# Writing out TensorE's last turn and moving both Gram matrices of it ahead of the older turn's layers

## The chip, the cores and the metric

One core of a Trainium2 chip. The metric is the device time of one execution in microseconds (us), the median of a few runs. One further execution was taken with the hardware profiler.

## The reference, cut to what matters

A recommendation model's forward pass over 2048 samples. For each sample, 26 embedding vectors of 128 numbers are looked up and stacked with the dense vector; all pairs of the 27 vectors are multiplied (a Gram matrix per sample), and the upper triangle feeds three dense layers.

```python
combined = concatenate([dense[:, None, :], e], axis=1)        # 2048 x 27 x 128
interactions = einsum('bfd,bgd->bfg', combined, combined)      # 27 x 27 per sample
z = concatenate([dense, interactions[:, iu0, iu1]], axis=1)    # 128 + 351
h = concatenate([z, dense], axis=1)                            # 607
h = maximum(h @ W_top1 + b_top1, 0)                            # 607 -> 512
h = maximum(h @ W_top2 + b_top2, 0)                            # 512 -> 256
y = h @ W_top3                                                 # 256 -> 1
```

## The kernel before, in words

The batch is cut into 8 turns of 256 samples, numbered 0 to 7, and each turn into two halves of 128. Every engine has its own program; they meet at semaphores. Turn t does its lookups and Gram matrices while the dense layers of turn t-1 run; the layers of turn 7 follow alone at the end.

**Getting the vectors.** Ten tables are looked up on TensorE (`look_up`, L274 to L287): VectorE makes a one-hot matrix (`make_onehot`, L428) and TensorE multiplies it with the table, split into a high and a low part (L285, L286). The other 16 vectors are gathered by GpSimd with indirect DMAs (L267) and transposed on TensorE (L299) in packs of four, four packs to a half. The moves of the transposed packs into `vecT` are ScalarE's (L537) for packs 0 and 2 and VectorE's (L435) for packs 1 and 3 of the second half. `transpose` for pack 2 waits for the move of pack 0, that for pack 3 for the move of pack 1.

**The Gram matrices.** `gram` (L313 to L320) is 256 matmul records to a half; `gram_ready_to_go` (L302) makes TensorE wait for the packs' moves and, for the second half, for the first half's results to have left PSUM. ScalarE (L546) and VectorE (L409) each move four pieces of the result to `gsb`, two when the first 128 matmuls are done (`gram_ready`) and two when all are.

**The spread.** Nine small DMAs to a half (`spread_triple`, L171 to L176, the DMA at L174) bring the triangle from `gsb` to `terms`. SyncE issues them in order, half 0 and then half 1, each half after both movers are done (`spread`, L194). In turn 7 SyncE issues five of the second half's nine, and ScalarE the other four.

**The layers.** `high_terms` (L551, ScalarE) and `low_terms` (L457, VectorE) split `terms` in two; the first layer (`layer1`, L322 to L340; matmuls L334, L335, L339) has four chunks, the second (`layer2`, L346) two, the third (`layer3`, L354) is one result. Their two PSUM banks alternate, so chunk c of `layer1` waits until ScalarE's `relu1` (L555) has emptied chunk c-2. `relu2` is L560; `store_y` (L563 to L569) moves the result (L567) and sends it out. `high_terms` of turn 7 stands behind `store_y` of turn 6 in ScalarE's program.

**The order.** Turn 0 is written out in TensorE's program. Turns 1 to 7 are one loop (L380), whose body has the first chunk of the older turn's `layer1` ahead of the first half's Gram matrices, and the other three, the second half's transposes and `layer2` between the two halves' Gram matrices, and `layer3` last. The older turn is turn-1. ScalarE and VectorE have turns 1 to 6 as a loop and turn 7 written out (`one_turn(TURNS - 1, False)`).

Of the kernel before, what the change touches and what calls it, by code (L numbers as in the profile page):

```python
# [7 lines left out]
TURNS = 8  # L8
# [19 lines left out]
PACKS = -(-GATHERS // PACK)  # L28
# [14 lines left out]
CHUNKS1, CHUNKS2 = HIDDEN1 // P, HIDDEN2 // P  # L43
# [8 lines left out]
def build(nc, dense_t, gather_ids, lookup_ids, gather_tables, lookup_tables, w_terms, b1, w2, b2, w3, out):  # L52
# [4 lines left out]
    with ExitStack() as ctx:  # L57
# [6 lines left out]
        def sem(name):  # L64
            return ctx.enter_context(nc.semaphore(name))
# [55 lines left out]
        scalar_gram = sem("scalar_gram")  # L121
# [49 lines left out]
        def spread_triple(queue, b, t):  # L171

            flat = "p j s -> p (j s)"
            queue.dma_start(terms[OFFSET[t]:OFFSET[t] + HEIGHT[t], b, 0:COLS, :].rearrange(flat),  # L174
                            gsb[ROWS * b:ROWS * b + HEIGHT[t], COLS * t:COLS * (t + 1), :].rearrange(flat))\
                 .then_inc(spread_in[b], 16)  # L176
# [96 lines left out]
        def _(pe):  # L273
# [28 lines left out]
            def gram_ready_to_go(turn, b):  # L302

                for k in range(max(0, PACKS - 3), PACKS):
                    pe.wait_ge(*pack_moved(turn, b, k))
                if b == 0:
                    pe.wait_ge(lookup_moved, turn * LOOKUPS + LOOKUPS)
                    pe.wait_ge(dense_moved, turn + 1)
                else:
                    pe.wait_ge(scalar_gram, turn * 2 + 1)  # L310
                    pe.wait_ge(vector_gram, turn * 2 + 1)

            def gram(b):  # L313
                for h in range(2):
                    for g in range(GROUP):
                        for q in range(QUADS):
                            at = b * P + ROWS * q + GROUP * h + g
                            last = pe.matmul(psG[ROWS * q:ROWS * q + VECTORS, h, g * VECTORS:(g + 1) * VECTORS],  # L318
                                             vecT[:, at, :], vecT[:, at, :], start=True, stop=True)
                    last.then_inc(gram_ready, 1)  # L320

            def layer1(m, c):  # L322
                if c == 0:
                    pe.wait_ge(high_ready, m * 2 + 2)

                    pe.wait_ge(mlp_moved, m * STEPS)
                    pe.wait_ge(item_low, ITEMS)
                    pe.wait_ge(constants_in, 16 * 4)
                elif c >= 2:
                    pe.wait_ge(mlp_moved, m * STEPS + c - 1)  # L330
                w = slice(c * P, (c + 1) * P)
                o = psM[c % 2][:, 0:SPAN]
                for j in range(TERMS):
                    pe.matmul(o, w1_high[:, j, w], terms_high[:, :, j, :], start=j == 0, stop=False)  # L334
                    pe.matmul(o, w1_low[:, j, w], terms_high[:, :, j, :], start=False, stop=False)  # L335
                if c == 0:
                    pe.wait_ge(low_ready, m * 2 + 2)
                for j in range(TERMS):
                    last = pe.matmul(o, w1_high[:, j, w], terms_low[:, :, j, :], start=False, stop=j == TERMS - 1)  # L339
                last.then_inc(mlp_ready, 1)  # L340

            def layer2(m, c, chunks):

                pe.wait_ge(mlp_moved, m * STEPS + max(chunks[-1] + 1, CHUNKS1 - 1 + c))
                for k in chunks:
                    last = pe.matmul(psM[c % 2][:, 0:SPAN], w2s[:, k, c * P:(c + 1) * P], h1[:, k, :],  # L346
                                     start=k == 0, stop=k == CHUNKS1 - 1)
                if chunks[-1] == CHUNKS1 - 1:
                    last.then_inc(mlp_ready, 1)
# [10 lines left out]
            def lookups_and_packs(turn, first=False):  # L360
                for u in range(MID):
                    look_up(turn, u, first)
                transpose(turn, 0, 0, first)
                transpose(turn, 0, 1, first)
                look_up(turn, MID, first)
                for k in range(2, PACKS):
                    transpose(turn, 0, k)
                for u in range(MID + 1, LOOKUPS):
                    look_up(turn, u, first)
# [7 lines left out]
            gram(1)  # L377

            FIRST, SECOND = range(CHUNKS1 // 2), range(CHUNKS1 // 2, CHUNKS1)
            with pe.Fori(1, TURNS) as turn:  # L380
                lookups_and_packs(turn)
                layer1(turn - 1, 0)
                gram_ready_to_go(turn, 0)
                gram(0)
                for c in range(1, CHUNKS1):
                    layer1(turn - 1, c)
                transpose(turn, 1, 0)
                transpose(turn, 1, 1)
                layer2(turn - 1, 0, FIRST)
                for k in range(2, PACKS):  # L390
                    transpose(turn, 1, k)
                layer2(turn - 1, 0, SECOND)
                layer2(turn - 1, 1, range(CHUNKS1))
                gram_ready_to_go(turn, 1)
                gram(1)
                layer3(turn - 1)

            last_turn = TURNS - 1
            for c in range(CHUNKS1):
                layer1(last_turn, c)  # L400
            pe.wait_ge(mlp_moved, last_turn * STEPS + CHUNKS1)
# [97 lines left out]
        def _(act):  # L499
# [39 lines left out]
            def gram(turn, b, first=False):  # L539
                if not first:  # L540

                    act.wait_ge(spread_in[b], turn * SPREAD)
                for h in range(2):
                    act.wait_ge(gram_ready, turn * 4 + 2 * b + h + 1)
                    for q in (0, 1):
                        last = move_gram(lambda to, of: act.activation(to, of, ACT.Copy), b, h, q)  # L546
                last.then_inc(scalar_gram, 1)
# [5 lines left out]
            def relu1(m, c):  # L553
                act.wait_ge(mlp_ready, m * STEPS + c + 1)
                act.activation(h1[:, c, :], psM[c % 2][:, 0:SPAN], ACT.Relu, bias=b1s[:, c:c + 1])\  # L555
                   .then_inc(mlp_moved, 1)

            def relu2(m, c):
                act.wait_ge(mlp_ready, m * STEPS + CHUNKS1 + c + 1)
                act.activation(h2[:, c, :], psM[c % 2][:, 0:SPAN], ACT.Relu, bias=b2s[:, c:c + 1])\  # L560
                   .then_inc(mlp_moved, 1)

            def store_y(m):  # L563
                act.wait_ge(mlp_ready, m * STEPS + STEPS)

                act.wait_ge(y_stored, m * 16 + 16)
                act.activation(y[:, :], psM[0][0:1, 0:SPAN], ACT.Copy).then_inc(mlp_moved, 1)  # L567
                act.wait_ge(mlp_moved, m * STEPS + STEPS)
                act.dma_start(out[:, bass.ds(m * SPAN, SPAN)], y[:, :]).then_inc(y_stored, 16)  # L569
# [37 lines left out]
            def one_turn(turn, more):  # L607
                for u in range(MID):
                    move_lookup(turn, u)
                    if u % 2 == 0 and 3 <= u // 2 + 2 < COUPLES:  # L610
                        spread_ids(turn, u // 2 + 2)
                high_terms(turn - 1, 0)
                high_terms(turn - 1, 1)
                pack(turn, 0, 0)
                pack(turn, 0, 1)
                move_lookup(turn, MID)
                if more:
                    spread_ids(turn + 1, 1)
                for k in range(2, PACKS):
                    pack(turn, 0, k)  # L620
                for u in range(MID + 1, LOOKUPS):
                    move_lookup(turn, u)
                    if u == MID + 1:
                        move_dense(turn)
                        if more:
                            spread_ids(turn + 1, 0)
                relu1(turn - 1, 0)
                gram(turn, 0)
                for c in range(1, CHUNKS1):
                    relu1(turn - 1, c)  # L630
                for k in S_PACKS[1]:
                    pack(turn, 1, k)
                if more:
                    spread_ids(turn + 1, 2)
                relu2(turn - 1, 0)
                relu2(turn - 1, 1)
                gram(turn, 1)
                store_y(turn - 1)
                if not more:
                    act.wait_ge(vector_gram, turn * 2 + 2)  # L640
                    for t in range(SP_TRIPLES, TRIPLES):
                        spread_triple(act, 1, t)

            with act.Fori(1, TURNS - 1) as turn:
                one_turn(turn, True)
            one_turn(TURNS - 1, False)
            last_turn = TURNS - 1
# [60 lines left out]
```

## Time and profile before

| | |
|---|---|
| median of 3 runs | 385.1 us (384.9 to 387.53) |
| the profiled execution | 385.19 us |
| its span, first to last instruction | 383.4 us |
| around the span | 1.79 us |
| mean granted TensorE clock | 0.96 |

How to read it: times in the rows are microseconds from the start of the span. PE is TensorE's matmuls, PEld its weight loads, DVE VectorE, ACT ScalarE, POOL GpSimd, SP SyncE; a q behind the name is the engine's sequencer, which issues DMAs. "issue" is time in which an engine waited for nothing that the profile shows.

### The profile page before, as it was taken

The page shows a single profiled execution, that of the slowest core. Times are in us where ns is not written, and L with a number is a line of the kernel's source. Part 1 is how long each engine was busy: PE and PEld are TensorE (multiplying, and loading weights), DVE is VectorE, ACT ScalarE, POOL GpSimd, SP SyncE. Part 2 cuts the span into 40 slices and gives each one's busy share as a digit, 9 for nine tenths or more (in the row PEclk, how much of TensorE's full clock was granted, in tenths as well). Part 3 has the DMA queues.
Part 4 walks back from the last instruction along what each step waited for, and adds up shares of the span by engine and source line. Part 5 has one row for each costly group of instructions (what it writes and reads, how often), then busy time and mean ns, then how long its engine had stood idle before and what let it go on. Part 6 is the DMA issues. An engine that isn't in the chain of part 4 may idle for free.

```text
span 383.4 us, 14123 instructions
## 1 busy us (share of the span) xinstructions
PE 337.1 (88%) x6176; PEld 312.0 (81%) x6176; DVE 251.8 (66%) x191; ACT 187.9 (49%) x327; POOL 252.1 (66%) x263
## 2 busy tenths in 40 slices
PE   0758758798999998999989999999999999999667
PEld 0758647798979987898979997998889997999465
DVE  2989773997439792797539792897379763963310
ACT  2466433366344743466434743475345643465322
POOL 2878877777777777777777777777777777700000
PEclk9969988899899999999999999999999999999959
DMA  6982533225233423234233433334233523210000
GB/s 245 396 243 70 166 126 104 74 81 151 62 97 101 112 89 84 80 90 144 64 90 99 117 82 103 83 93 122 68 96 90 147 58 94 75 27 9 21 13 0
DMA packets 22819, 38.96 MB, mean 102 GB/s; under 512 B 6920, under 2 KB 11664, under 8 KB 22800
## 3 DMA queue, kind: packets, MB, share of 16 engines
q1 hardware_dynamic: 14316, 21.24, 17.3%
q0 software_dynamic: 8192, 16.79, 16.6%
q10 hardware_dynamic: 292, 0.67, 0.5%
q8 instruction: 12, 0.20, 0.2%
q14 instruction: 7, 0.06, 0.0%
HBM read 35.52 MB, written 0.01 MB: 93 GB/s over the span
## 4 chain that ended last, share of the span: by engine, by line
PE 79%; issue 6%; DVE 5%; DMA 4%; ACT 2%; SPq 2%; ACTq 1%
PE psT L285 18%; PE psT L286 17%; PE psG L318 15%; PE psM L346 7%; PE psM L334 5%; PE psM L335 4%; PE psM L339 4%; DMA ids<-lookup_ids 4%; PE psT L299 4%; PE psG L299 3%; DVE onehot L428 3%; PE psM L354 2%; DVE table_low L453 1%; SPq L169 1%; ACT gsb L546 1%
## 5 line engine op out<-in xcount | busy, mean ns | idle before, releaser
L267 POOL DMA_INDIRECT rows<-tbl,idx x256 | 251.3, 982 | 83.9 <-issue 76.5
L428 DVE TENSOR_TENSOR onehot<-psI,row_number 128x2048 fp32r<-128x2048 f32 x80 | 178.6, 2282 | 36.2 <-ACT psI L509 22.1
L285 PE MATMUL psT<-onehot,table_high 128*128 128x256 f32 x640 | 162.7, 293 | 20.8 <-DVE table_low L453 12.3
L286 PE MATMUL psT<-onehot,table_low 128*128 128x256 f32 x640 | 159.7, 289 | 0.0
L285 PEld LDWEIGHTS psT<-onehot,table_high 128*128 128x128 f32 x640 | 126.7, 198 | 24.8 <-issue 18.1
L286 PEld LDWEIGHTS psT<-onehot,table_low 128*128 128x128 f32 x640 | 126.9, 198 | 0.0
L527 ACT ACTIVATE vecT<-psT 128x256 f32<-128x256 f32 x80 | 55.6, 698 | 67.3 <-PE psT L286 64.9
L318 PE MATMUL psG<-vecT 128*27 128x27 f32 x4096 | 59.3, 195 | 15.8 <-issue 8.4
L409 DVE COPY gsb<-psG 27x432 f32<-27x432 f32 x64 | 38.8, 606 | 51.0 <-PE psG L318 45.5
L318 PEld LDWEIGHTS psG<-vecT 128*27 128x27 f32 x4096 | 48.3, 105 | 28.8 <-issue 25.4
L546 ACT ACTIVATE gsb<-psG 27x432 f32<-27x432 f32 x64 | 33.3, 521 | 54.7 <-PE psG L318 49.4
L334 PE MATMUL psM<-terms_high,w_high 128*128 128x256 f32 x128 | 35.5, 306 | 6.8 <-ACT terms_high L551 6.8
L335 PE MATMUL psM<-terms_high,w_low 128*128 128x256 f32 x128 | 34.3, 297 | 0.0
L509 ACT ACTIVATE psI<-ids 128x512 f32<-128x512 int32 x40 | 27.3, 683 | 11.8 <-DMA ids<-lookup_ids 11.7
L334 PEld LDWEIGHTS psM<-terms_high,w_high 128*128 128x128 f32 x128 | 26.6, 208 | 7.6 <-ACT terms_high L551 7.3
L346 PE MATMUL psM<-h,w2s 128*128 128x256 f32 x128 | 30.2, 380 | 0.7 <-ACT h L555 0.7
L555 ACT ACTIVATE h<-psM,b1s 128x256 f32<-128x256 f32 x32 | 15.2, 474 | 27.5 <-PE psM L339 27.4
L335 PEld LDWEIGHTS psM<-terms_high,w_low 128*128 128x128 f32 x128 | 26.5, 207 | 0.0
L346 PEld LDWEIGHTS psM<-h,w2s 128*128 128x128 f32 x128 | 23.1, 190 | 3.4 <-ACT h L555 0.8
L435 DVE COPY vecT<-psT 128x512 f32<-128x512 f32 x16 | 11.1, 692 | 21.2 <-PE psT L299 21.2
L339 PE MATMUL psM<-terms_low,w_high 128*128 128x256 f32 x128 | 21.8, 295 | 0.0
L537 ACT ACTIVATE vecT<-psG 128x512 f32<-128x512 f32 x32 | 19.8, 692 | 0.0
(28 smaller groups left out, 171.1 us busy)
## 6 DMA issues: line engine op xcount, KB each, us to landing
ids<-lookup_ids SPq DMA_DIRECT2D x40, 256.0 KB, 3.9
rows<-tbl,idx POOLq DMA_INDIRECT x256
stage<-tbl SPq DMA_DIRECT2D x7, 512.0 KB, 11.0
stage<-w_terms SPq DMA_DIRECT2D x5, 256.0 KB, 2.7
gsb<-tbl SPq DMA_DIRECT2D x2, 512.0 KB, 7.5
terms<-dense_t SPq DMA_DIRECT2D x8, 128.0 KB, 2.5
terms<-gsb SPq DMA_DIRECT2D x15, 39.0 KB
terms<-gsb SPq DMA_DIRECT2D x15, 36.0 KB
```

The costliest lines, as they stand in the source:

```text
L267: pool.indirect_dma_start(out=rows[b][:, s, :], out_offset=None, in_=table, in_offset=bass.IndirectOffsetOnAxis(ap=idx[:, 2 * turn + b, s: ...
L285: pe.matmul(o, table_high[u][:, k, :], hot, start=k == 0, stop=False)
L286: last = pe.matmul(o, table_low[u][:, k, :], hot, start=False, stop=k == BLOCKS - 1)
L318: last = pe.matmul(psG[ROWS * q:ROWS * q + VECTORS, h, g * VECTORS:(g + 1) * VECTORS], vecT[:, at, :], vecT[:, at, :], start=True, stop=True)
L334: pe.matmul(o, w1_high[:, j, w], terms_high[:, :, j, :], start=j == 0, stop=False)
L335: pe.matmul(o, w1_low[:, j, w], terms_high[:, :, j, :], start=False, stop=False)
L339: last = pe.matmul(o, w1_high[:, j, w], terms_low[:, :, j, :], start=False, stop=j == TERMS - 1)
L346: last = pe.matmul(psM[c % 2][:, 0:SPAN], w2s[:, k, c * P:(c + 1) * P], h1[:, k, :], start=k == 0, stop=k == CHUNKS1 - 1)
L409: return move(gsb[ROWS * b:ROWS * b + VECTORS, :, at:at + GROUP], psG[ROWS * q:ROWS * q + VECTORS, h, 0:GROUP * VECTORS] .rearrange("f (g ...
L428: dve.tensor_tensor(onehot[u % HOTS][:, :, :], psI[n][:, u % 2, :].unsqueeze(1).to_broadcast([P, BLOCKS, SPAN]), row_number[:, :].unsqueez ...
L527: act.activation(vecT[:, :, 1 + GATHERS + u], psT[u % 2][:, 0:SPAN], ACT.Copy)\
L546: last = move_gram(lambda to, of: act.activation(to, of, ACT.Copy), b, h, q)
```

## The change

On TensorE the loop ends one turn earlier, and turn 7 is written out behind it in another order: the second half's four packs of transposes and its Gram matrices come right behind the first half's, and chunks 1 to 3 of turn 6's `layer1`, its `layer2` and its `layer3` follow.

On ScalarE, in turn 7 only, `relu1` of chunks 1 to 3 and both `relu2` of turn 6 move behind the four spread DMAs, and `store_y` with them. One wait for ScalarE's own Gram moves is added ahead of those DMAs. In turns 1 to 6 ScalarE's order is as before. The programs of VectorE, SyncE and GpSimd are unchanged.

```diff
-            with pe.Fori(1, TURNS) as turn:
+            with pe.Fori(1, TURNS - 1) as turn:
                 lookups_and_packs(turn)
...
             last_turn = TURNS - 1
+            lookups_and_packs(last_turn)
+            layer1(last_turn - 1, 0)
+            gram_ready_to_go(last_turn, 0)
+            gram(0)
+            for k in range(PACKS):
+                transpose(last_turn, 1, k)
+            gram_ready_to_go(last_turn, 1)
+            gram(1)
+            for c in range(1, CHUNKS1):
+                layer1(last_turn - 1, c)
+            for c in range(CHUNKS2):
+                layer2(last_turn - 1, c, range(CHUNKS1))
+            layer3(last_turn - 1)
             for c in range(CHUNKS1):
                 layer1(last_turn, c)
...
                 gram(turn, 0)
-                for c in range(1, CHUNKS1):
-                    relu1(turn - 1, c)
+                if more:
+                    for c in range(1, CHUNKS1):
+                        relu1(turn - 1, c)
                 for k in S_PACKS[1]:
                     pack(turn, 1, k)
                 if more:
                     spread_ids(turn + 1, 2)
-                relu2(turn - 1, 0)
-                relu2(turn - 1, 1)
+                    relu2(turn - 1, 0)
+                    relu2(turn - 1, 1)
                 gram(turn, 1)
-                store_y(turn - 1)
                 if not more:
+
+                    act.wait_ge(scalar_gram, turn * 2 + 2)
                     act.wait_ge(vector_gram, turn * 2 + 2)
                     for t in range(SP_TRIPLES, TRIPLES):
                         spread_triple(act, 1, t)
+                    for c in range(1, CHUNKS1):
+                        relu1(turn - 1, c)
+                    relu2(turn - 1, 0)
+                    relu2(turn - 1, 1)
+                store_y(turn - 1)
```

## Rows read from the trace of the kernel before

**Rows 1.** The chain that ended last, from 364 us: start, us, what
```profile
364.18 2.37 DMA terms<-gsb
366.58 0.64 ACT terms_high L551
```
**Rows 2.** Timeline of TensorE, turn 7 and the end: start, us, instruction
```profile
345.20 2.36 PE L318 MATMUL psG<-vecT 128*27 128x27 f32 x256
...
350.47 0.28 PE L334 MATMUL psM<-terms_high,w_high 128*128 128x256 f32 x1
...
351.91 1.04 PE L299 MATMUL psT<-ident,rows 128*128 128x128 f32 x8
...
357.20 2.36 PE L318 MATMUL psG<-vecT 128*27 128x27 f32 x256
...
367.26 0.58 PE L334 MATMUL psM<-terms_high,w_high 128*128 128x256 f32 x1 [6.83 <-ACT terms_high L551]
...
369.99 0.41 PE L334 MATMUL psM<-terms_high,w_high 128*128 128x256 f32 x1
...
372.55 0.41 PE L334 MATMUL psM<-terms_high,w_high 128*128 128x256 f32 x1
...
376.58 3.69 PE L346 MATMUL psM<-h,w2s 128*128 128x256 f32 x16 [0.66 <-ACT h L555]
```
**Rows 3.** Timeline of ScalarE, same stretch
```profile
336.84 1.19 ACT L551 ACTIVATE terms_high<-terms 128x512 fp32r<-128x512 f32 x2
...
346.58 2.12 ACT L546 ACTIVATE gsb<-psG 27x432 f32<-27x432 f32 x4 [0.80 <-PE psG L318]
...
352.54 0.67 ACT L537 ACTIVATE vecT<-psT 128x512 f32<-128x512 f32 x1
...
361.13 0.23 ACTq L569 DMA_DIRECT2D y_out<-y  x1
361.40 3.63 ACTq L174 DMA_DIRECT2D terms<-gsb  x4
...
375.96 0.47 ACT L555 ACTIVATE h<-psM,b1s 128x256 f32<-128x256 f32 x1 [0.96 <-PE psM L339]
...
381.47 0.37 ACT L567 ACTIVATE y<-psM 1x256 f32<-1x256 f32 x1 [0.68 <-PE psM L354]
```
**Rows 4.** Timeline of VectorE, same stretch
```profile
346.59 2.46 DVE L409 COPY gsb<-psG 27x432 f32<-27x432 f32 x4 [4.97 <-PE psG L318]
352.98 0.69 DVE L435 COPY vecT<-psT 128x512 f32<-128x512 f32 x1 [3.92 <-PE psT L299]
...
358.60 2.47 DVE L409 COPY gsb<-psG 27x432 f32<-27x432 f32 x4 [3.18 <-PE psG L318]
```
**Rows 5.** The spread DMAs of turn 7 by line: duration min/median/max, first and last start
```profile
L174 SPq DMA_DIRECT2D terms<-gsb x14: 642/727/777, 349.1 to 364.1; - x14
```
**Rows 6.** Timeline of TensorE, Gram matmuls of turns 0 and 1
```profile
45.72 2.73 PE L318 MATMUL psG<-vecT 128*27 128x27 f32 x168 [0.97 <-ACT vecT L527]
52.38 1.31 PE L318 MATMUL psG<-vecT 128*27 128x27 f32 x88 [3.93 <-issue]
...
91.84 3.17 PE L318 MATMUL psG<-vecT 128*27 128x27 f32 x207
96.41 0.63 PE L318 MATMUL psG<-vecT 128*27 128x27 f32 x49 [1.40 <-issue]
...
108.12 3.83 PE L318 MATMUL psG<-vecT 128*27 128x27 f32 x256
```
**Rows 7.** The page's DMA queues: packets, MB, share of 16 engines
```profile
q8 instruction: 12, 0.20, 0.2%
```
**Rows 8.** TensorE by stretch: us, PE busy (count), granted clock, DMA share, GB/s
```profile
96.90:100.20 3.30, 3.30 (x28) 0.50 0.24 65
...
363.20:373.30 10.10, 6.04 (x28) 0.50 0.07 17
344.00:361.00 17.00, 16.44 (x595) 1.00 0.05 13
```

## The prediction

> **What bounds the kernel now.** I read the chain of waits first. Before turn 7 ends it is TensorE almost throughout; then it leaves TensorE, goes through ScalarE's and SyncE's spread DMAs of turn 7's second half, through the landing of the last of them (2.37 us from its issue at 364.18) and through `high_terms` (0.64 us from 366.58), and returns to TensorE for the last turn's layers [rows 1]. The timeline of TensorE shows the price: after turn 6's third layer it stands idle for 6.83 us, until 367.26 [rows 2]. The reader should see what that wait hangs on. The second half's Gram matrices begin at 357.20 and are out at 359.56 [rows 2]; VectorE's moves of them end at 358.60 + 2.47 = 361.07 [rows 4]; ScalarE issues its four DMAs from 361.40 to 365.03 [rows 3]. So the end of the kernel is a chain of latencies behind `gram(1)` of turn 7, and all work ahead of it that could follow it (three chunks of `layer1`, all of `layer2`) lengthens that chain. What stands behind the first layer's start at 367.26 is fixed: 383.4 - 367.26 = 16.1 us, and part of it runs at half clock: 0.50 from 363.2 to 373.3, against 1.00 through 344 to 361 [rows 8]. A chunk of `layer1` takes 372.55 - 369.99 = 2.56 us at 1.2 GHz and 351.91 - 350.47 = 1.44 us at 2.4 GHz [rows 2].
>
> The profiled execution took 385.19 us, 1.79 us more than its span and 0.09 us over the median of 385.1. The sum goes against 385.19.
>
> **What the change adds besides the order: code that runs for the first time.** Of TensorE's matmuls 704 are turn 0's, 772 are the loop's body and 68 are the last layers' (160 + 512 + 32 for lookups, Gram and transposes, and 64 + 4 for the layers). So 1544 are written in the program, 3088 instructions with their weight loads, and there are 12 packets of 0.20 MB on the instruction queue [rows 7]: 257 instructions, or some 128 matmuls, to a packet. I take it that each packet is a block of TensorE's code, and that a block is fetched when the one ahead of it is entered. What supports it is where a Gram sequence stalls with no engine named: behind 168 of 256 matmuls in turn 0 (3.93 us of "issue"), behind 207 in turn 1, the loop's first pass (1.40 us) [rows 6]. Counted through the program these are matmuls 176 + 168 = 344 and 704 + 188 + 207 = 1099, 755 apart, which with some 26 loop and wait instructions is six blocks of 256. In turn 7, the loop's seventh pass, both Gram sequences run through in 2.36 us [rows 2].
> A Gram sequence has 512 instructions, so two block borders, and one whole block of 128 matmuls between them, which takes 1.18 us at turn 7's pace. How long is it from entering a block until the next may start? In turn 1 the border ahead of the stall is at matmul 207 - 128 = 79, that is 91.84 + 79/207 x 3.17 = 93.05; the stall ended at 96.41: 3.36 us. In turn 0 it is matmul 40, 46.37 to 52.38: 6.0 us [rows 6]. The stall to expect is 3.36 - 1.18 = 2.2 us, upper bound 6.0 - 1.18 = 4.8, and lower bound 0, from the second sequence of turn 1, which shows no stall but takes 3.83 us [rows 6]. I take 2.3 us, near the low measured end, because the spread and gather traffic around turn 7's Gram matrices is light (DMA share 0.05 in 344 to 361 [rows 8]). The lookups take 32 instructions in 1.9 us, so a block lasts 15 us there, and the fetch is hidden.
> The Trainium skill, page "Runtime: NRT & Kernel Launch", section "Instruction fetch mechanics", agrees on the block (16 KiB, 256 instructions) and adds that crossing a block border is mostly hidden, and that full unrolling is to be preferred to branches. By that rule the stalls here would be nothing, and this is the first rival below; the 3.93 and 1.40 us of the trace speak against it where code is as dense as a Gram sequence.
>
> **TensorE up to the second Gram matrices.** `gram(0)` starts at 345.20 as before (lookups, transposes and the first chunk are in the same order) and ends at 345.20 + 2.36 + 2.3 = 349.86. VectorE's two moves of its second part take half of 2.46 us, to 351.15 [rows 4]; ScalarE's half of 2.12, to 351.0 [rows 3]. Packs: transposes of 0 and 1 take 0.87 us beside that; the moves of pack 0 (ScalarE, 0.67 us [rows 3]) end at 351.7, of pack 1 (VectorE, 0.69 us [rows 4]) at 351.85; transposes of pack 2 and 3 follow (to 352.15, 352.6), and their moves, the last at 353.45. These moves used to lie beside the layers; now TensorE waits for them, 353.5 - 349.86 - 4 x 0.43 = 1.9 us. `gram(1)` runs 353.5 to 353.5 + 2.36 + 2.3 = 358.15, against 359.56: earlier by only 1.4 us, though 7.9 us of layers were moved behind it.
>
> **The spread.** VectorE's last two moves end at 359.5 (361.07 before). SyncE must first issue the first half's nine. It may begin 2.1 us later than before, at 351.15, and takes 9 x 0.77 = 6.9 us (0.727 us each [rows 5] and the step between), to 358.1, so it is free in time. Then five more beside ScalarE's four, which run 359.55 to 359.55 + 3.63 = 363.2 [rows 3]; the last lands at 359.55 + (364.18 - 361.40) + 2.37 = 364.7, against 366.55. The added wait for ScalarE's own moves costs nothing: they are done when VectorE's are. SyncE's and GpSimd's queues carry nothing new.
>
> **What is queued behind ScalarE's DMAs.** Here the change gives the gain back. `relu1` of chunks 1 to 3, `relu2` and `store_y` of turn 6 stand behind the four DMAs, and `high_terms` of turn 7 behind them all. TensorE does chunks 1 and 2 from 358.15 (done at 361.0 at full clock, 363.3 at half) and cannot start chunk 3 before `relu1(1)` has freed its bank: 363.2 + 0.47 = 363.7. Chunk 3 ends at 365.15, its `relu1` at 365.7 (0.47 us [rows 3]), `layer2` starts at 365.8. From `layer2`'s start to the end of `store_y`'s move the last turn needs 381.47 + 0.37 - 376.58 = 5.26 us [rows 2, 3], so 371.05 here; 0.27 us for the output's DMA issue (361.13 to the next at 361.40 [rows 3]); 1.19 us for both `high_terms` [rows 3]: the last turn's `layer1` starts at 372.55 instead of 367.26. That is 5.3 us later, although `terms` have lain ready since 364.7.
>
> **The clock behind that.** Before, 6.83 us of idleness left the first 6.04 us of layers at 0.50. Four chunks took about 8.7 us, at 2.4 GHz they take 5.76, so 2.9 us could be won. Against that, a stall of 1.40 us inside a Gram sequence was enough for 3.3 us at 0.50 soon after (96.9 to 100.2 [rows 8]), and here TensorE idles 2.7 us ahead of chunk 3 and 1.9 us ahead of the last layers. Bounds 0 and 2.9; I take back 1.3. Half clock in chunks 1 and 2 costs nothing, as it is hidden beside ScalarE's DMAs. The loop's branch that falls away is under 0.5 us, with layers in TensorE's queue beside it: nothing.
>
> **Sum.** +5.3 - 1.3 = +4.0 us: 385.19 + 4.0 = 389.2 us. With the clock's bounds alone 387.6 to 390.5; with the longest stalls (2.5 us more, twice) up to 395.5.
>
> **Rivals.**
> *No stall: the code is there in time.* For it: the second Gram sequence of turn 1 crossed two borders without an idle gap, and the last layers' code before shows none. Against it: rows 6. Then `gram(0)` ends at 347.56, `gram(1)` runs 351.15 to 353.5, VectorE's moves end at 355.0, ScalarE's DMAs at 358.65, 4.5 us ahead of the case above, and the last `layer1` starts at 368.1: +0.85 us, less 0 to 2.9 for the clock. 383.1 to 386.0, middle 384.6 us: not slower. Even then the gain is spent on ScalarE's order. It decides if a first-run Gram sequence takes under about 3 us. Chance 0.28.
> *A fetch on the path at the loop's exit as well.* By the count the loop ends within a few instructions of a block's border (1476 matmuls, 2952 instructions, and the waits). If the first block of turn 7 is not kept through the passes, TensorE waits once for a whole fetch before the first lookup, 3.36 us, and VectorE's one-hots, which wait for TensorE, shift with it: 389.2 + 3.4 = 392.6 us. Against it: the code behind the loop showed no such wait before, though 6.83 us of other waiting could hide it. Chance 0.12.
> *TensorE's idleness alone decides.* If the landing of the spread were still last, as before, the start would be 364.7 + 0.68 = 365.4, or -1.9 us, and with all of the clock -4.8: 380.4 us. Against it: `high_terms` is behind `store_y` in ScalarE's program, and ScalarE works in order. Chance 0.03.
>
> **How the numbers follow.** My forecast has 0.57. About 1% (3.9 us, so above 389.0 or below 381.2) is what a measurement of this kernel can tell from no change. Of my case about two thirds lies above 389.0 (0.38), and all of the exit case (0.12): 0.50 slower. The rest of my case (0.19) and the no-stall rival (0.28) are within 1%: 0.47. Faster by over 1% is 0.03. The range, 384.6 to 392.7, leaves out the lower half of the no-stall case, the last rival and the longest stalls; the forecast's own is 387.6 to 391.5.
>
> **What would show it.** Right: "issue" gaps of some 2 us in both of turn 7's Gram sequences, each 4.7 us long; about 18 packets of instructions instead of 12; the last DMA landing near 365; the first matmul of the last layers released by `high_terms` near 372.5, with `terms` long landed; more than 0.50 of clock in the last 16 us. Wrong: Gram sequences of 2.4 us in turn 7 (the no-stall rival), an idle gap ahead of the first lookup (the exit), a last `layer1` that starts right behind the landing (ScalarE's queue not the bound), or a clock at 0.50 for 6 us as before, which gives 390.5.

## The result, and the profile after

The changed kernel took 392.89 us (median of 4 runs, 391.69 to 394.52) against 385.56 us for the kernel before in the same runs: ratio 1.018, 95% interval 1.013 to 1.024. It is slower, as forecast, but by more than forecast: 389.2 us was the value, and the median stands 0.2 us above the upper end of the range (392.7). By the ratio, on the 385.19 us that the forecast was added to, it is 392.3 us.

The execution that was profiled took 394.52 us with a span of 392.7 us, 9.3 us over the span before. The page, busy time and the instruction queue:

```profile
PE 341.6 (87%) x6176; PEld 314.2 (80%) x6176; DVE 251.8 (64%) x191; ACT 187.7 (48%) x327; POOL 252.2 (64%) x263
...
q8 instruction: 18, 0.29, 0.3%
```

TensorE runs the same 6176 matmuls, but there are 18 instruction packets where there were 12 [rows 7]: six more for 772 more matmuls in the program, 129 to a packet. The timeline of TensorE from turn 7's Gram matrices on:

```profile
348.67 1.80 PE L318 MATMUL psG<-vecT 128*27 128x27 f32 x188
352.72 0.76 PE L318 MATMUL psG<-vecT 128*27 128x27 f32 x68 [2.25 <-issue]
353.41 1.35 PE L299 MATMUL psT<-ident,rows 128*128 128x128 f32 x8
355.42 1.94 PE L299 MATMUL psT<-ident,rows 128*128 128x128 f32 x8 [0.66 <-ACT vecT L551]
358.30 2.33 PE L318 MATMUL psG<-vecT 128*27 128x27 f32 x170 [0.94 <-DVE vecT L449]
362.60 0.91 PE L318 MATMUL psG<-vecT 128*27 128x27 f32 x86 [1.98 <-issue]
...
368.71 0.39 PE L334 MATMUL psM<-terms_high,w_high 128*128 128x256 f32 x1 [2.12 <-ACT h L569]
...
370.97 3.72 PE L346 MATMUL psM<-h,w2s 128*128 128x256 f32 x16 [0.56 <-ACT h L569]
...
377.76 0.41 PE L334 MATMUL psM<-terms_high,w_high 128*128 128x256 f32 x1 [1.92 <-ACT terms_high L565]
...
385.92 3.69 PE L346 MATMUL psM<-h,w2s 128*128 128x256 f32 x16 [0.66 <-ACT h L569]
```

The reader should see two things. Each Gram sequence is broken once, by 2.25 and 1.98 us of "issue", where before each ran through in 2.36 us [rows 2]. And the last layers start 29.1 us behind the first Gram matmul (377.76 - 348.67); before it was 22.1 us (367.26 - 345.20). ScalarE's timeline says what held them (line numbers have moved: L546, L551, L555 and L567 of before are L560, L565, L569 and L581):

```profile
363.57 1.05 ACT L560 ACTIVATE gsb<-psG 27x432 f32<-27x432 f32 x2 [2.28 <-PE psG L318]
364.88 3.25 ACTq L174 DMA_DIRECT2D terms<-gsb  x4
368.18 0.84 ACT L569 ACTIVATE h<-psM,b1s 128x256 f32<-128x256 f32 x2 [3.56 <-issue]
370.44 0.47 ACT L569 ACTIVATE h<-psM,b1s 128x256 f32<-128x256 f32 x1 [1.42 <-PE psM L339]
...
375.88 0.37 ACT L581 ACTIVATE y<-psM 1x256 f32<-1x256 f32 x1 [0.68 <-PE psM L354]
376.28 0.23 ACTq L583 DMA_DIRECT2D y_out<-y  x1
376.56 1.15 ACT L565 ACTIVATE terms_high<-terms 128x512 fp32r<-128x512 f32 x2 [0.31 <-ACT y L581]
```

ScalarE's four DMA issues end at 368.13, `relu1` of chunk 1 starts 0.05 us later, and `high_terms` starts when `store_y` has issued its DMA. It waits for no landing: the chain of waits has no spread DMA's landing in it any more. TensorE by stretch (us, busy and count, granted clock, DMA share, GB/s):

```profile
348.67:358.30 9.63, 5.78 (x273) 0.78 0.03 6
...
378.00:381.00 3.00, 3.00 (x16) 0.50 0.00 0
```

Of the 9.3 us, 3.47 lie ahead of turn 7's first Gram matmul (348.67 against 345.20), in turns whose code and order are the same. The other 5.8 us (392.7 - 348.67 = 44.0 against 38.2) are turn 7's.

### The profile page after: what moved, and what is told of

The parts are those of the page before. It is cut to its first block, busy times and chain, and to the rows that moved or that the text cites. A ratio compares the mean times of both kernels' runs of the same rounds, so it can differ in the third digit from the quotient of the medians.

```text
span 392.7 us, 14109 instructions
## 1 busy us (share of the span) xinstructions
PE 341.6 (87%) x6176; PEld 314.2 (80%) x6176; DVE 251.8 (64%) x191; ACT 187.7 (48%) x327; POOL 252.2 (64%) x263
## 4 chain that ended last, share of the span: by engine, by line
PE 78%; issue 7%; DVE 6%; DMA 4%; ACT 3%; SPq 2%; ACTq 1%
PE psT L285 17%; PE psT L286 17%; PE psG L318 16%; PE psM L346 7%; PE psM L334 4%; PE psM L335 4%; PE psM L339 4%; DMA ids<-lookup_ids 4%; PE psT L299 4%; PE psG L299 3%; DVE onehot L442 3%; PE psM L354 2%; DVE table_low L467 2%; SPq L169 1%; ACTq L174 1%
## 5 line engine op out<-in xcount | busy, mean ns | idle before, releaser
L318 PE MATMUL psG<-vecT 128*27 128x27 f32 x4096 | 62.3, 197 | 22.0 <-issue 12.8
L318 PEld LDWEIGHTS psG<-vecT 128*27 128x27 f32 x4096 | 50.1, 107 | 35.9 <-issue 30.5
L560 ACT ACTIVATE gsb<-psG 27x432 f32<-27x432 f32 x64 | 33.3, 521 | 63.6 <-PE psG L318 63.2
L334 PE MATMUL psM<-terms_high,w_high 128*128 128x256 f32 x128 | 34.6, 301 | 4.0 <-ACT h L569 2.1
L334 PEld LDWEIGHTS psM<-terms_high,w_high 128*128 128x128 f32 x128 | 25.7, 201 | 5.3 <-ACT terms_high L565 2.4
L569 ACT ACTIVATE h<-psM,b1s 128x256 f32<-128x256 f32 x32 | 15.1, 474 | 28.1 <-PE psM L339 23.5
L346 PEld LDWEIGHTS psM<-h,w2s 128*128 128x128 f32 x128 | 23.2, 190 | 4.2 <-ACT h L569 1.6
L299 PE MATMUL psT<-ident,rows 128*128 128x128 f32 x128 | 19.0, 298 | 1.1 <-ACT vecT L551 1.1
```

The source lines that it names most:

```text
L299: last = pe.transpose(pack_bank(b, k)[:, s * P:(s + 1) * P], rows[b][:, k * PACK + s, :], ident[:, :])
```

## The experiments

Times "from the first Gram matmul" are turn 7's, to the start of the last matmul, so that whatever differs in turns 0 to 6 is left out: 35.9 us before, 41.7 us in the changed kernel. In a run's diff, lines marked - are those of the kernel that it was made from: the kernel before, or the changed kernel for e3, f1, f2, f4 and g1.

**The changed kernel again (e0_after_again), no edit.**

> The changed kernel once more, in more rounds, to see how much of the 7.3 us between the medians lies in turn 7. My sum has 5.3 us to the start of the last layers less the clock; the profile has 5.8 us from turn 7's first Gram matmul to the end (44.0 against 38.2 us) and 3.5 us ahead of it, in code that is the same. If those 3.5 us are chance, the median here is 4 to 6.5 us over the kernel before (389.5 to 392) and a second profile has turn 7's first Gram matmul within 1.5 us of 345.2. If the change also slows turns 0 to 6, the first Gram matmul is again at 348 or later and the median at 392.5 or more.

Measured: 392.16 us against 385.72, ratio 1.014 (1.009 to 1.019). The second profile has 40.9 us from the first Gram matmul, 0.8 us less than the first: from the first sequence to the second it is 8.5 us and not 9.6, and the second takes 0.3 us longer:

```profile
347.83 1.80 PE L318 MATMUL psG<-vecT 128*27 128x27 f32 x188
351.65 0.76 PE L318 MATMUL psG<-vecT 128*27 128x27 f32 x68 [2.02 <-issue]
356.36 2.11 PE L318 MATMUL psG<-vecT 128*27 128x27 f32 x170 [0.94 <-DVE vecT L449]
360.63 1.24 PE L318 MATMUL psG<-vecT 128*27 128x27 f32 x86 [2.17 <-issue]
```

The gaps stand behind the same 188 and 170 matmuls. The first Gram matmul came at 347.83, between the two expectations, and the median is 6.4 us over the kernel before, at the top of the first one's 4 to 6.5. What lies ahead of turn 7 is taken up below.

**Turn 7 written out, in the old order (e1_written_out_only).**

```diff
-            with pe.Fori(1, TURNS) as turn:
+            with pe.Fori(1, TURNS - 1) as turn:
...
+            turn = TURNS - 1
+            lookups_and_packs(turn)
+            layer1(turn - 1, 0)
...
```

> Turn 7 written out behind the loop on TensorE, in the order of before; ScalarE as before. My theory (code that runs for the first time is fetched too slowly for a Gram sequence): issue gaps of 2.0 to 2.5 us in both Gram sequences of turn 7, each 4.6 to 5.1 us instead of 2.4, gram(1) ends 4.5 us later against the first Gram matmul (18.9 instead of 14.4 us), 18 instruction packets, and 3.5 to 4.5 us more in all. Rival (the gaps come with the new order, which runs two Gram sequences close together): with 9.7 us of layers between them no gap, or one only in the second, and 0 to 1 us more in all.

Measured: 392.19 us, ratio 1.018 (1.013 to 1.023): as slow as the changed kernel, with ScalarE's program untouched and the old order kept. From the first Gram matmul 41.1 us. The timeline of TensorE:

```profile
346.29 1.80 PE L318 MATMUL psG<-vecT 128*27 128x27 f32 x188
349.97 0.76 PE L318 MATMUL psG<-vecT 128*27 128x27 f32 x68 [1.88 <-issue]
...
361.88 1.19 PE L318 MATMUL psG<-vecT 128*27 128x27 f32 x118
363.64 1.29 PE L318 MATMUL psG<-vecT 128*27 128x27 f32 x128 [0.58 <-issue]
367.10 0.27 PE L318 MATMUL psG<-vecT 128*27 128x27 f32 x10 [2.16 <-issue]
```

The gaps are there with 11.2 us between the sequences (350.73 to 361.88), so they don't come with the new order. In the second sequence they stand behind 118 and 246 matmuls, exactly 128 apart. That is as it should be if the stalls lie at fixed places of the code: from the stall behind 188 matmuls to the next one there are 68 + 36 + 32 + 118 = 254 matmuls here (the rest of the sequence, three chunks of `layer1`, transposes and `layer2`, the head of the next sequence) and 68 + 16 + 170 = 254 in the changed kernel.

This is the main result: writing the turn out costs the whole loss. But it costs more than I expected (3.5 to 4.5 us; 6.5 in the medians, 5.2 in turn 7). Behind the first stall the clock fell: the three chunks, 350.70 to 356.60, ran at 0.71 and took 5.9 us, where they took 4.35 before (347.56 to 351.91). The second sequence, with its two gaps, took 5.3 us instead of 2.2. The last layers started 28.6 us behind the first Gram matmul (374.92, released by the landing as before), 6.6 later, and 1.3 us of that came back behind them.

**The new order without new code (e2_new_order_in_the_loop).** TensorE's loop body takes the new order and still runs to turn 7; ScalarE's order is new in every turn.

```diff
             with pe.Fori(1, TURNS) as turn:
...
                 gram(0)
-                for c in range(1, CHUNKS1):
-                    layer1(turn - 1, c)
-                transpose(turn, 1, 0)
...
+                for k in range(PACKS):
+                    transpose(turn, 1, k)
+                gram_ready_to_go(turn, 1)
+                gram(1)
+                for c in range(1, CHUNKS1):
+                    layer1(turn - 1, c)
...
```

> The new order in turns 1 to 7, on TensorE and ScalarE, with the loop as long as before, so that turn 7's code is not new. To be read in turn 7 alone, from its first Gram matmul to the end. My theory: no issue gaps, gram(0) and gram(1) 2.4 us each, so 44.0 - 4.5 = 39.5 us (39 to 40.5), still over the 38.2 us of before because ScalarE's four DMAs stand ahead of relu1. Rival (the gaps belong to the order): gaps of 2 us again and 44 us. In all, every turn now exposes the packs' moves: some 2 to 4 us more in each of six turns, 12 to 25 us slower than before.

Measured: 438.85 us in all, 53 us slower where 12 to 25 were expected: turns 2 to 6 take 50.6 to 51.8 us each, where they took 41.6 to 42.9. What does that in those turns was not followed up. In turn 7, TensorE's timeline:

```profile
398.31 2.36 PE L318 MATMUL psG<-vecT 128*27 128x27 f32 x256
404.43 3.10 PE L318 MATMUL psG<-vecT 128*27 128x27 f32 x256 [0.79 <-DVE vecT L432]
```

No issue gap; `gram(1)` begins 6.1 us behind `gram(0)` (9.6 and 8.5 in the two profiles of the changed kernel, 12.0 before). From `gram(0)` to the last matmul 36.1 us, against 35.9, and to the end 38.4, against 38.2; I had expected 39 to 40.5. The last layers start later than before (421.81 - 398.31 = 23.5 us, against 22.1), behind 1.93 us of idleness instead of 6.83, and 1.2 us come back in the last layers. With code that has run before, the new order brings nothing in turn 7, and ends as late as the old one.

**Where the order's gain went, first run (e3_synce_issues_all).**

```diff
-        SP_TRIPLES = 5
+        SP_TRIPLES = TRIPLES
```

> The changed kernel, but SyncE issues all nine spread DMAs of the last half and ScalarE none. My theory (ScalarE's DMAs hold up relu1, and with it store_y and high_terms): relu1 of chunk 1 comes 3.3 us earlier, the last landing some 4 us later (about 9 us behind VectorE's last move, not 5), and both then meet near the same time; the last layers start 2.5 to 3.5 us earlier against the first Gram matmul (26 instead of 29.1 us), and the kernel is 2 to 3.5 us faster than the changed one. Rival (the landing is what matters, as before): the last layers start later, by 2 to 4 us, and so does the end.

Measured: 390.5 us, 1.7 us less than e0_after_again's 392.16 (ratios to the kernel before 1.012, 1.008 to 1.016, and 1.014, 1.009 to 1.019; they overlap), so in the whole time the 2 to 3.5 us that I expected are not shown. In turn 7 the effect is plain, 37.2 us from the first Gram matmul to the last matmul where the changed kernel has 40.9 to 42.0. Some 1.5 us of that is the clock, full in the last layers (390.3 - 376.84 = 13.5 us, 14.9 to 15.0 in two of the changed kernel's profiles). The rest is earlier work: the last layers start 26.0 us behind the first Gram matmul, as expected, not 28.3 to 30.8. ScalarE's timeline, and the first matmul of the last layers:

```profile
366.71 0.47 ACT L569 ACTIVATE h<-psM,b1s 128x256 f32<-128x256 f32 x1 [0.63 <-PE psM L339]
...
375.64 1.15 ACT L565 ACTIVATE terms_high<-terms 128x512 fp32r<-128x512 f32 x2 [0.32 <-ACT y L581]
...
376.84 0.38 PE L334 MATMUL psM<-terms_high,w_high 128*128 128x256 f32 x1 [1.93 <-ACT terms_high L565]
```

`relu1` now waits for TensorE alone, and `high_terms` still for `store_y`, though SyncE's queue is busy to 373.18.

**Where the order's gain went, second run (f2_relu_ahead).**

```diff
+                    relu1(turn - 1, 1)
                     act.wait_ge(scalar_gram, turn * 2 + 2)
...
-                    for c in range(1, CHUNKS1):
+                    for c in range(2, CHUNKS1):
                         relu1(turn - 1, c)
```

> The changed kernel with relu1 of chunk 1 ahead of ScalarE's four DMAs, not behind them. My theory (TensorE waits for ScalarE's queue, not for the spread): chunk 3 no longer waits, layer2 starts about 1 us earlier against the first Gram matmul (21.3 instead of 22.3 us), the last layers too, and the DMAs 0.5 to 1 us later without effect; 0.5 to 1.5 us faster than the changed kernel. Rival (the landing decides): 0.5 to 1 us slower.

Measured: 390.83 us, ratio 1.012 (1.007 to 1.017). `layer2` starts 20.7 us behind the first Gram matmul (21.5 in the second profile of the changed kernel), the last layers 27.5 (28.3). The DMAs began later (363.82 - 347.36 = 16.5 us behind the first Gram matmul, 15.4 there) and the last layers still earlier, which speaks for ScalarE's queue and against the landing. By itself this run is weak: three profiles of the changed kernel have 29.1, 28.3 and 30.8 us for the last layers, 2.5 us apart, and the ratios overlap. e3_synce_issues_all, and `high_terms` behind `store_y` in every one of these timelines, carry the point.

**Moving the borders (f1_borders_moved, g1_borders_moved_by_matmuls).** First 80 do-nothing instructions, then 32 small matmuls at the head of turn 7.

```diff
             last_turn = TURNS - 1
+            for n in range(80):
+                pe.nop(nofuse=True)
```

> The changed kernel with 80 instructions that do nothing at the head of turn 7 on TensorE. In the changed kernel turn 7's two Gram sequences stall behind 188 and 170 matmuls. My theory (a stall comes where TensorE enters a block of 256 instructions that is still being fetched): 80 instructions are 40 matmuls, so the gaps move to about matmul 148 and 130, each still near 2 us, and the time stays within 2 us. Rival (the gaps come from what the neighbours do at that moment, DMAs or the movers): they stay near 188 and 170.

TensorE's program in this kernel is that of the changed kernel, row for row: the 80 instructions were left out of it. So it measured a third time the same (392.83 us, gaps of 2.24 and 1.61 us behind 188 and 170), and says nothing for or against either side. Its timeline is still worth reading for the clock. There it was full between the Gram sequences and in the last layers, and at 0.56 in turn 6's `layer2` instead (368.60 to 375.00), which took 6.49 us where it took 3.72 in the first profile. The last layers started 30.8 us behind the first Gram matmul, and the whole is 42.0 us.

```diff
             last_turn = TURNS - 1
+            for n in range(32):
+                pe.matmul(psM[1][:, 0:64], table_high[0][:, n % BLOCKS, :], table_high[1][:, 0, 0:64], start=True, stop=True)
```

> The changed kernel with 32 extra small matmuls at the head of turn 7 (64 instructions with their weight loads, results not used). The do-nothing instructions of f1_borders_moved left no trace in TensorE's program, so this asks the same once more. My theory: the stalls of turn 7's two Gram sequences move from behind 188 and 170 matmuls to behind 156 and 138, and stay near 2 us each; the kernel 1 to 4 us slower than the changed one, for the extra matmuls. Rival (the stalls belong to what the neighbours do): they stay at 188 and 170.

Measured: 394.63 us, ratio 1.019 (1.011 to 1.027), and in TensorE's timeline:

```profile
349.09 1.50 PE L318 MATMUL psG<-vecT 128*27 128x27 f32 x156
352.64 1.03 PE L318 MATMUL psG<-vecT 128*27 128x27 f32 x100 [2.05 <-issue]
357.62 1.78 PE L318 MATMUL psG<-vecT 128*27 128x27 f32 x138 [0.94 <-DVE vecT L451]
361.93 1.36 PE L318 MATMUL psG<-vecT 128*27 128x27 f32 x118 [2.54 <-issue]
```

156 and 138, to the matmul. The stalls belong to positions in the code, and with 128 matmuls between two of them in e1_written_out_only, and 254 with a few waits between the sequences, to blocks of 256 instructions.

**The spread on three queues, in the kernel before (f3_before_gpsimd_helps).**

```diff
-        SP_TRIPLES = 5
+        SP_TRIPLES = 4
+        ACT_TRIPLES = 7
...
+            pool.wait_ge(scalar_gram, 2 * TURNS)
+            pool.wait_ge(vector_gram, 2 * TURNS)
+            for t in range(ACT_TRIPLES, TRIPLES):
+                spread_triple(pool, 1, t, spread_pool)
```

> The kernel before with the last half's nine spread DMAs on three queues: SyncE four, ScalarE three, GpSimd two. In the kernel before the issue is 3.6 us of the idle stretch. My theory: ScalarE's last issue starts 0.8 us earlier, so the last layers start 0.8 to 1 us earlier, if GpSimd's two land no later than the others. Rival (a DMA of GpSimd takes longer to issue and land): they land after 366.5 and the kernel is 0 to 2 us slower.

Measured: 384.96 us against 385.26, ratio 0.997 (0.994 to 1.001). From the first Gram matmul 34.8 us, 1.1 less than before. Turn 7 is as expected; in the whole time it can't be told from nothing.

**Both orders by branches (f4_order_by_branches).**

```diff
-        SP_TRIPLES = 5
+        SP_TRIPLES = TRIPLES
...
-            with pe.Fori(1, TURNS - 1) as turn:
+            with pe.Fori(1, TURNS) as turn:
...
+                with pe.If(turn < TURNS - 1):
+                    for c in range(1, CHUNKS1):
+                        layer1(turn - 1, c)
...
```

> The new order in turn 7 without code that runs for the first time: the loop goes to turn 7 again and branches on TensorE skip the older turn's chunks 1 to 3, layer2 and layer3 there; these follow behind the loop. ScalarE in the changed order, and all nine DMAs on SyncE. My theory: no gaps in turn 7's Gram sequences, so against e3_synce_issues_all (37.2 us from the first Gram matmul to the last matmul) 4 to 4.5 us less, 32.8 to 33.5, and against the kernel before (35.9 us) 2.5 to 3 us less. Over the whole kernel 382.5 to 384 us, less 0.1 to 0.3 us a turn for the four branches: 383 to 385. Rival (the order itself costs what the change lost, or each branch stalls TensorE): 386 us or more.

Measured: 401.65 us, with executions from 387.12 to 406.71, far more scattered than any other kernel's. Turn 7's Gram sequences have no gap (2.2 and 2.9 us from first to last start), and 34.2 us follow the first, 1.7 less than before and 3.0 less than in e3_synce_issues_all; I had expected 4 to 4.5 less. But turns 0 to 6 lost far more. The page of this kernel, and TensorE's timeline in turns 4 and 6, all from its slowest execution (406.71 us):

```profile
q8 instruction: 30, 0.49, 0.5%
...
203.37 0.58 PE L285 MATMUL psT<-onehot,table_high 128*128 128x256 f32 x1 [4.62 <-issue]
...
232.66 0.61 PE L318 MATMUL psG<-vecT 128*27 128x27 f32 x49 [1.18 <-issue]
...
298.60 0.58 PE L285 MATMUL psT<-onehot,table_high 128*128 128x256 f32 x1 [4.43 <-issue]
...
328.55 0.61 PE L318 MATMUL psG<-vecT 128*27 128x27 f32 x49 [1.24 <-issue]
```

30 instruction packets, though 1600 matmuls are written in its program and 2316 in the changed kernel's, which had 18: blocks were fetched again on later passes, which none of the kernels with a plain loop shows. In turns 4 and 6 TensorE waits 4.4 to 4.6 us with no engine named ahead of its first lookup, and its first Gram sequence stalls behind 207 matmuls, the same place as in turn 1, the first pass [rows 6]. These four gaps are 11.5 of the 23.2 us by which turn 7's first Gram matmul comes later than before (368.37 against 345.20). Why the branches bring the fetches back, and only in some turns, was not tried. The rival, in its second form, was right for the whole time.

**Keeping TensorE busy ahead of the last layers (g3_busy_tensore, g2_busy_and_gpsimd).** Both are the kernel before, the second with the GpSimd edit above, and do 44 extra matmuls whose results nobody reads.

```diff
             last_turn = TURNS - 1
+            for n in range(44):
+                pe.matmul(psM[1][:, 0:SPAN], table_high[0][:, n % BLOCKS, :],
+                          table_high[1][:, 0:2, :], start=True, stop=True)
             for c in range(CHUNKS1):
                 layer1(last_turn, c)
```

> The kernel before with the same 44 extra matmuls alone. The clock term of my sum by itself: no stretch at 0.50 behind 363 us, four chunks of layer1 in 5.8 us instead of 8.7, 33.0 us from turn 7's first Gram matmul to the last matmul instead of 35.9, and 2.5 to 3 us faster than the kernel before (382 to 383.5). Rival (the extra matmuls bring nothing to the clock, or their code comes late and holds up the last layers): 385 us or more.

> f3_before_gpsimd_helps with 44 matmuls, results not used, between turn 6's layer3 and turn 7's layer1, where TensorE stood idle. If the half clock behind that idleness is worth 2.9 us and the earlier landing 1.1 us: 31.9 us from turn 7's first Gram matmul to the last matmul (35.9 before, 34.8 in f3_before_gpsimd_helps), and 381 to 382.5 us. If the clock falls nevertheless, or the extra matmuls reach into the last layers: 34 us or more and no gain over f3_before_gpsimd_helps.

Measured: g3_busy_tensore 383.35 us, ratio 0.993 (0.991 to 0.996); g2_busy_and_gpsimd 382.81 us, 0.992 (0.988 to 0.995), both against 385.91. From the first Gram matmul 33.2 and 32.5 us. The first is as expected; the second misses its 31.9 and its 381 to 382.5 by a little. TensorE by stretch in g3_busy_tensore, the extra matmuls and their end, then the first layer:

```profile
362.40:369.30 6.90, 5.61 (x45) 1.00 0.13 32
369.40:375.20 5.80, 5.80 (x48) 1.00 0.00 0
```

The clock stays at 1.00 (2.4 GHz), and four chunks take 5.8 us. Both are faster than the kernel before and the changed one, and g2_busy_and_gpsimd has the lowest median here. The 0.7 us between the two in turn 7 is the GpSimd part; in the medians (0.5 us) the intervals overlap.

## Why the prediction came out as it did

**Code that runs for the first time: right, and the heart of it.** 18 packets, gaps of 2.25 and 1.98 us (2.02 and 2.17 in the second profile) where 2.3 each were taken, sequences of 4.7 and 5.2 us. The "no stall" rival is out. Its price was sound: it had the last layers 22.9 us behind the first Gram matmul (368.1 - 345.20), and e2_new_order_in_the_loop, which has no stall, has 23.5. So is, for dense code, the rule that the prediction cites from the Trainium skill, page "Runtime: NRT & Kernel Launch", section "Instruction fetch mechanics", that crossing a block's border is mostly hidden: hidden in the lookups, not in a Gram sequence. What I had not drawn from my own sum is how much of the result this alone decides. e1_written_out_only has the same loss without any change of order.

**Between the Gram sequences: under-sized.** I had 3.64 us from the end of `gram(0)` to `gram(1)`; it was 4.9 in the first profile (358.30 - 353.41). The clock was at 0.78 over the stretch, the four packs' transposes took 1.35 + 1.94 us instead of 4 x 0.43, and the moves behind them came later. The second profile shows 1.00 there and `gram(1)` 8.53 us behind `gram(0)`, close to the 8.3 of my sum. So this term varies with the clock, which I had priced only for the last layers. The third profile, f1_borders_moved, shows the same of turn 6's `layer2`: at 0.56 it cost 2.8 us more, in the part that the sum took at full clock.

**ScalarE's order: right.** `relu1` behind the DMAs, `high_terms` behind `store_y`, terms landed and waiting. e3_synce_issues_all moved the last layers' start as expected, and f2_relu_ahead points the same way. The last layers started 29.1 us (28.3 and 30.8 in the other two profiles) behind the first Gram matmul; the sum had 27.35, and before had 22.1. The last rival (the landing decides) is out.

**The clock at the end: right in size.** 392.7 - 377.76 = 14.9 us, my sum 16.1 - 1.3 = 14.8. One stretch at 0.50, shorter than before. The other two profiles have 15.0 (391.1 - 376.12) and 13.5 us (391.7 - 378.20), the last with no half clock there. So the 1.3 us taken back was a choice between two bounds, and that it fits the first two so well is in part luck. g3_busy_tensore shows that the whole term, 2.9 us by my sum, is worth 2.6 in turn 7 (35.86 - 33.22).

**The exit of the loop: no fetch on the path there.** The `layer3` that closes turn 6 on TensorE ended at 326.1 (325.10 + 1.02), and turn 7's first Gram matmul followed 22.5 us later, as before (322.7 to 345.2). The upper end of the range, 392.7, was this rival's time. That the measured time lies beside it owes nothing to its mechanism; the forecast's own range ended at 391.5 and was missed.

**What the sum did not have.** It gave +4.0 us; turn 7 shows +5.8, +5.1 and +6.1 in three profiles, and the medians +7.3, +6.4 and +7.6. In the first two the 1.8 and 1.1 us over the sum are the term between the Gram sequences (1.3 and 0.2 us) and the second sequence, which took 5.2 and 5.5 us instead of 4.66; in the third it is mostly `layer2` at 0.56, less what the full clock behind it gave back. The remaining 1.3 to 1.5 us lie ahead of turn 7. The first Gram matmul of turn 7, counted from the first matmul of the kernel, came at 334.1, 335.6, 335.5 and 336.2 us in four kernels whose turn 7 is in the loop in the old order, and at 334.6, 335.9, 336.0, 336.2, 337.2 and 339.3 in six with it written out (the one with extra matmuls ahead left aside). That overlaps, and single profiles are set beside medians here. Whether the written-out turn slows the turns ahead of it by about 1 us, or this is chance, stays open.

So: the direction, the stalls and ScalarE's order came as forecast. Mis-sized were the stretch between the Gram sequences, the second sequence and where the clock falls, and the 1.3 to 1.5 us ahead of turn 7 had no term at all: the sum is too small by a little under half of what was measured.

## What to carry to other kernels

Before writing a loop's turn out, ask how densely it issues: here 512 instructions in 2.4 us could not be supplied at first run, while 32 in 1.9 us could, and each dense sequence lost 2 us. Where a chain is shortened by moving work behind it, follow the engine that now has both in its queue: here what TensorE gained ended behind ScalarE's four DMA issues. And an idle stretch ahead of the last dense work costs twice, once itself and once in the clock behind it; harmless matmuls in it brought 0.7%, which no reordering here did.

## What was not expected of the hardware

- The stall's place in the code is exact: it moved by 32 matmuls when 64 instructions were put some 23 us ahead of it, and two stalls of one sequence were 128 matmuls apart.
- Four short branches in TensorE's loop body raised the instruction packets to 30, from the changed kernel's 18, and spread the executions from 387.1 to 406.7 us.
- GpSimd's two spread DMAs took 1.10 us to issue together and did not land last: what released `high_terms` at 367.48 was one of ScalarE's, issued at 364.97.
